# A transformer block on one core: the first block's second query/key half prepared ahead of the steps, and the weighing of a mixed step behind its first FFN piece

### What is the reference?

```python
q, k, v = jnp.split(x @ Wqkv, 3, axis=-1)            # 16 heads of 16
q, k = _apply_rope(q, k)
allowed = (dist <= 0) & (dist >= -(w - 1))           # w = 128
scores = jnp.einsum('bhqd,bhkd->bhqk', q, k) / jnp.sqrt(jnp.float32(d))
weights = jax.nn.softmax(jnp.where(allowed, scores, -jnp.inf), axis=-1)
x = _layernorm(x + jnp.einsum('bhqk,bhkd->bhqd', weights, v) @ Wout)
h = jax.nn.silu(_tlin(x, w1_w, w1_s)) * _tlin(x, w2_w, w2_s)   # 256 -> 1024
h = jax.nn.gelu(_tlin(h, h1_w, h1_s))                          # 1024 -> 1024
h = jax.nn.gelu(_tlin(h, h2_w, h2_s))                          # 1024 -> 1024
x = _layernorm(x + _tlin(h, w3_w, w3_s))                       # 1024 -> 256
```

### Which lines change?

Block 0's second half is rotated on VectorE ahead of the step loop, copied to a pair of tiles of its own (`half1_hi`, `half1_lo`, in room that the FFN uses later), and stored right behind the first half. For all halves the low part goes to a new tile `qk_lo` instead of over `rope_q`. With that VectorE's rotation no longer waits for a store (`qk_out`); ScalarE and GpSimd wait for it where they overwrite `qk_hi` and `qk_lo`. The stores of block 0's first half leave out the heads that went to `qk_s` directly. The load of `xT` for block 1 goes ahead of these stores. To make room, `h1_s` becomes the same tiles as `h0_s`, with waits at the two places where their uses meet. In a mixed step the weighing stands behind the first FFN piece; before, it stood between scores and transposes in all steps.

```diff
-        h1_s = [sb(f"h1_s{i}", [P, TB]) for i in range(2)]
+        h1_s = h0_s
...
-        qk_hi = sb("qk_hi", [P, 2, TB], F32R)
+        qk_hi, qk_lo = sb("qk_hi", [P, 2, TB], F32R), sb("qk_lo", [P, 2, TB], F32R)
...
+        half1_hi, half1_lo = sb("half1_hi", [P, 2, TB], F32R), sb("half1_lo", [P, 2, TB], F32R)
...
# SyncE: store_high, store_low
+                src = half1_hi if n == 1 else qk_hi
+                lo = 32 if n == 0 else 0
-                for rows, parts in ((slice(0, 64), slice(0, 2)), (slice(64, 128), slice(0, 3, 2))):
+                for rows, parts in ((slice(lo, 64), slice(0, 2)), (slice(64 + lo, 128), slice(0, 3, 2))):
...
-                sp.dma_start(rows_d[hf][0:64, 2], rope_q[0:64]).then_inc(qk_out, 16)
-                sp.dma_start(rows_d[hf][64:128, 1], rope_q[64:128]).then_inc(qk_out, 16)
+                src, lo = half1_lo if b == 0 and hf == 1 else qk_lo, 32 if b == 0 and hf == 0 else 0
+                for rows, part in ((slice(lo, 64), 2), (slice(64 + lo, 128), 1)):
+                    sp.dma_start(rows_d[hf][rows, part], src[rows].bitcast(F32)).then_inc(qk_out, 16)
...
# SyncE: ahead of the steps
+            sp.wait_ge(first_done, 6)
+            sp.dma_start(xT_raw[:], xT[1]).then_inc(xT_in, 16)
             store_high(0, 0)
             store_low(0, 0)
-            sp.wait_ge(first_done, 6)
-            sp.dma_start(xT_raw[:], xT[1]).then_inc(xT_in, 16)
             load_qk(0, 1)
+            store_high(0, 1)
+            store_low(0, 1)
...
-                if T == FIRST_ROPE[1] + 2:
-                    store_high(0, 1)
-                    store_low(0, 1)
+                if T == 2:
                     load_qk(0, 2)
...
# TensorE
+                b, f = divmod(T - FFN_AT, STEPS)
+                mixed = 0 <= b < NB
                 if T < STEPS * NB:
                     scores(T)
-                if LAG_WEIGH <= T < STEPS * NB + LAG_WEIGH:
+                if LAG_WEIGH <= T < STEPS * NB + LAG_WEIGH and not mixed:
                     weigh_behind(T - LAG_WEIGH)
                 if LAG_TURN <= T < STEPS * NB + LAG_TURN:
                     prob_transpose(T - LAG_TURN)
...
-                if T == FIRST_ROPE[1]:
-                    pe.wait_ge(rope_read, 3)
-                b, f = divmod(T - FFN_AT, STEPS)
-                if 0 <= b < NB:
+                if mixed:
                     for q in range(STEP_PIECES * f, STEP_PIECES * f + STEP_PIECES):
                         piece(b, q)
+                        if q == STEP_PIECES * f and LAG_WEIGH <= T < STEPS * NB + LAG_WEIGH:
+                            weigh_behind(T - LAG_WEIGH)
...
# ScalarE: qk_top, h1_copy
-                wait_count(act, qk_out, QK_STORES * n)
+                if b > 0:
+                    act.wait_ge(qk_out, QK_STORES * n)
...
-                wait_count(act, h1_out[m % 2], 16 * (KH // 2 * b + m // 2))
+                if m < 2:
+                    act.wait_ge(h0_split, KH * (b + 1))
+                else:
+                    act.wait_ge(h1_out[m % 2], 16 * (KH // 2 * b + m // 2))
...
             first_group_low(act, 1)
+            qk_top(0, 1)
...
# VectorE: rope_first, gating, and ahead of the steps
                 wait_count(dve, qk_low, n)
-                wait_count(dve, qk_out, QK_STORES * n)
...
-                wait_count(dve, h0_split, KH * b + m - 1)
+                if m < 2:
+                    wait_count(dve, h1_out[m], 16 * KH // 2 * b)
+                else:
+                    dve.wait_ge(h0_split, KH * b + m - 1)
...
+            def first_rotate(hf):
+                dve.wait_ge(first_done, 2 * hf + 1)
+                rope_first(0, hf, ps_first["A", hf])
+                dve.wait_ge(first_done, 2 * hf + 2)
+                rope_second(ps_first["B", hf])
+                dve.wait_ge(rope_read, 2 * hf + 2)
+                dve.tensor_tensor(rope_p[:, 0, :], rope_p[:, 0, :], rope_q[:, 0, :], ALU.subtract)
+                dve.tensor_tensor(rope_p[:, 1, :], rope_p[:, 1, :], rope_q[:, 1, :], ALU.add).then_inc(rope_sum, 1)
...
+            dve.tensor_tensor(qk_lo[:], rope_p[:], qk_hi[:].bitcast(F32), ALU.subtract).then_inc(qk_low, 1)
+            first_rotate(1)
...
-                if T == FIRST_ROPE[0]:
-                    dve.wait_ge(first_done, 3)
-                    rope_first(0, 1, ps_first["A", 1])
-                if T == FIRST_ROPE[1]:
-                    dve.wait_ge(first_done, 4)
-                    rope_second(ps_first["B", 1])
...
# GpSimd: qk_bottom, and ahead of the steps
-                pool.tensor_tensor(rope_q[:].bitcast(F32R), rope_p[:], qk_hi[:].bitcast(F32),
-                                   ALU.subtract).then_inc(qk_low, 1)
+                if b > 0:
+                    pool.wait_ge(qk_out, QK_STORES * n)
+                hi, lo = (half1_hi, half1_lo) if n == 1 else (qk_hi, qk_lo)
+                pool.tensor_tensor(lo[:], rope_p[:], hi[:].bitcast(F32), ALU.subtract).then_inc(qk_low, 1)
...
+            qk_bottom(0, 1)
...
-                if T == FIRST_ROPE[1]:
-                    rotate(0, 1)
...
-                if T == FIRST_ROPE[1] + 1:
-                    qk_bottom(0, 1)
```

More of the change, by code:

```diff
@@ L77 @@
 H1_LOAD = 16 * NB + 13
-FIRST_ROPE = (1, 2)
 HALVES = (slice(0, TB // 2), slice(TB // 2, TB))
@@ L331, in first_group_low @@
                 lo = SLOT * r
-                eng.dma_start(qk_s[0][lo + 32:lo + 48, 0, j].bitcast(F32), rope_q[at:at + HALF]).then_inc(qk_in[0], 16)
+                eng.dma_start(qk_s[0][lo + 32:lo + 48, 0, j].bitcast(F32), qk_lo[at:at + HALF].bitcast(F32)).then_inc(qk_in[0], 16)
                 eng.dma_start(qk_s[0][lo + 16:lo + 32, 1, j].bitcast(F32),
-                              rope_q[64 + at:64 + at + HALF]).then_inc(qk_in[0], 16)
+                              qk_lo[64 + at:64 + at + HALF].bitcast(F32)).then_inc(qk_in[0], 16)
         block = ctx.enter_context(nc.Block())
@@ L357, in store_high @@
                         sp.wait_ge(qk_in[g % NQK], qk_count(g))
-                for rows, parts in ((slice(0, 64), slice(0, 2)), (slice(64, 128), slice(0, 3, 2))):
+                lo = 32 if n == 0 else 0
+                for rows, parts in ((slice(lo, 64), slice(0, 2)), (slice(64 + lo, 128), slice(0, 3, 2))):
                     sp.dma_start(rows_d[hf][rows, parts],
-                                 qk_hi[rows].bitcast(F32).unsqueeze(1).broadcast_to([64, 2, 2, TB])
+                                 src[rows].bitcast(F32).unsqueeze(1).broadcast_to([64 - lo, 2, 2, TB])
                                  ).then_inc(qk_out, 16)
@@ L826, in qk_top @@
                 act.wait_ge(rope_sum, n + 1)
-                wait_count(act, qk_out, QK_STORES * n)
-                act.activation(qk_hi[:], rope_p[:], ACT.Copy).then_inc(qk_high, 1)
+                if b > 0:
+                    act.wait_ge(qk_out, QK_STORES * n)
+                dst = half1_hi if n == 1 else qk_hi
+                act.activation(dst[:], rope_p[:], ACT.Copy).then_inc(qk_high, 1)
             def copy_scores(T):
@@ L872, in h0_top @@
                 act.wait_ge(gate_ready, KH * b + m + 1)
+                if b == 0:
+                    act.wait_ge(qk_out, 2 * QK_STORES)
                 wait_count(act, ffn_done, UNITS * b)
@@ L947, in _ @@
                         qk_top(a, hf)
-                if T == FIRST_ROPE[1] + 1:
-                    qk_top(0, 1)
                 for j in range(SLOTS):
@@ L1121, in _ @@
             dve.tensor_tensor(s12_half[:], s1_half[:], s2_s[:], ALU.mult).then_inc(const_set, 1)
[L1122 to L1128, removed]
+            def first_rotate(hf):
[6 more added lines that the diff above has]
+                dve.tensor_tensor(rope_p[:, 1, :], rope_p[:, 1, :], rope_q[:, 1, :], ALU.add).then_inc(rope_sum, 1)
+            first_rotate(0)
             dve.tensor_scalar(take_s[:], bias_s[:], 1.0, None, ALU.is_gt)
@@ L1133, in _ @@
             dve.wait_ge(rope_sum, 1)
-            dve.tensor_tensor(rope_q[:].bitcast(F32R), rope_p[:], qk_hi[:].bitcast(F32),
-                              ALU.subtract).then_inc(qk_low, 1)
+            dve.tensor_tensor(qk_lo[:], rope_p[:], qk_hi[:].bitcast(F32), ALU.subtract).then_inc(qk_low, 1)
+            first_rotate(1)
             dve.wait_ge(const_set, 4)
```

### What does the profiler show before the change?

How to read it: one execution, slowest core, us unless ns; L and a number is a source line. 1 busy time by engine, 2 the same in 40 slices (tenths; PEclk the granted TensorE clock), 3 DMA queues, 4 the chain that set the end, 5 groups by cost and what they waited for, 6 DMA issues and landing times.

```text
span 1371.4 us, 21111 instructions
## 1 busy us (share of the span) xinstructions
PE 1295.4 (94%) x7332; PEld 1026.8 (75%) x7332; DVE 675.4 (49%) x1358; ACT 610.7 (45%) x1773; POOL 400.6 (29%) x459
## 2 busy tenths in 40 slices
PE   5668989999999999999999999999999999999997
PEld 3436668777777777777777677888888888888886
DVE  3877745855755765755755753412323223233222
ACT  2754744644644643643644642434333333333321
POOL 1653764542542542542432330400101001011000
PEclk7778999999999999999999999999999999999999
DMA  5873698687687587587589558562122121121110
GB/s 148 250 195 88 187 298 280 205 267 216 196 260 236 184 259 248 174 258 246 178 242 287 197 183 301 189 232 70 46 62 70 39 70 60 49 69 47 39 32 16
DMA packets 90011, 228.82 MB, mean 167 GB/s; under 512 B 11185, under 2 KB 20017, under 8 KB 89777
## 3 DMA queue, kind: packets, MB, share of 16 engines
q1 hardware_dynamic: 89616, 227.08, 52.9%
q10 hardware_dynamic: 288, 0.39, 0.1%
HBM read 155.34 MB, written 62.91 MB: 159 GB/s over the span
## 4 chain that ended last, share of the span: by engine, by line
PE 84%; DVE 3%; ACT 3%; DMA 3%; SPq 2%; issue 2%; POOL 2%; ACTq 0%; DVEq 0%; POOLq 0%
PE bank L714 35%; PE bank L788 26%; PE bank L774 7%; PE bank L638 4%; PE bank L651 3%; PE bank L624 3%; PE bank L549 3%; PE bank L569 1%; PE bank L558 1%; DMA qk_d<-rope_q 1%; ACT prob L845 1%; DMA wh_raw<-in_wh 1%; PE bank L608 1%; PE bank L721 1%; DMA ring_lo<-w_lo_d 0%
## 5 line engine op out<-in xcount | busy, mean ns | idle before, releaser
L714 PE MATMUL bank<-h_hi,ring_hi 128*128 128x512 f32 x512 | 206.8, 404 | 3.8 <-POOL ring_lo L1277 3.7
L788 PE MATMUL bank<-h_hi,wh_hi 128*128 128x512 f32 (+1 forms) x520 | 201.4, 387 | 0.0
L788 PE MATMUL bank<-h_lo,wh_hi 128*128 128x512 f32 (+1 forms) x520 | 201.3, 387 | 0.0
L714 PE MATMUL bank<-h_hi,ring_lo 128*128 128x512 f32 x512 | 201.1, 393 | 0.0
L1304 POOL TENSOR_TENSOR prob<-prob,inv 128x512 f32<-128x512 f32 x128 | 133.0, 1041 | 231.6 <-DVE inv L1042 231.6
L788 PE MATMUL bank<-h_hi,wh_lo 128*128 128x512 f32 (+1 forms) x520 | 200.6, 386 | 0.0
L714 PE MATMUL bank<-h_lo,ring_hi 128*128 128x512 f32 x512 | 200.4, 391 | 0.0
L845 ACT ACTIVATE prob<-merged_s,low 128x128 f32<-128x128 f32 x512 | 198.4, 398 | 0.0
L1227 DVE TENSOR_TENSOR h_lo<-h_s,h_hi 128x512 fp32r<-128x512 f32 x63 | 43.7, 693 | 287.5 <-ACT h_hi L977 287.5
L835 ACT ACTIVATE merged_s<-bank 128x256 f32<-128x256 f32 x192 | 63.2, 381 | 262.5 <-PE bank L624 262.4
L973 ACT ACTIVATE h_s<-bank,sh_s 128x512 f32<-128x512 f32 x63 | 43.5, 690 | 275.7 <-PE bank L788 275.7
(11 more groups left out here) (117 smaller groups left out, 2526.9 us busy)
## 6 DMA issues: line engine op xcount, KB each, us to landing
ring_hi<-w_hi_d SPq DMA_DIRECT2D x84, 512.0 KB, 5.1
ring_lo<-w_lo_d SPq DMA_DIRECT2D x84, 512.0 KB, 5.9
qk_s<-qk_d SPq DMA_DIRECT2D x124, 192.0 KB, 5.0
qk_d<-qk_hi SPq DMA_DIRECT2D x32, 512.0 KB, 6.2
h_d<-h_s SPq DMA_DIRECT2D x64, 256.0 KB, 5.4
h_in<-h_d SPq DMA_DIRECT2D x64, 256.0 KB, 2.7
qk_d<-rope_q SPq DMA_DIRECT2D x32, 256.0 KB, 6.2
ring_raw<-in_wffn SPq DMA_DIRECT2D x12, 512.0 KB, 6.3
```

Source lines behind the costliest of these rows:

```text
L714: mm = pe.matmul(acc[:, :], w, a, start=(first and n == 0), stop=(last and n == 2))
L788: mm = pe.matmul(acc[:, tok], w, a, start=(k == 0 and n == 0), stop=(k == KH - 1 and n == 2))
```

### How fast was the old version?

| what | value |
|---|---|
| time, median of 3 runs | 1368.59 us (1368.13 to 1373.08) |
| the profiled execution's own time | 1373.19 us |
| its span in the profile | 1371.4 us |
| TensorE matmul busy | 1295.4 us (94%) |
| VectorE busy | 675.4 us (49%) |
| ScalarE busy | 610.7 us (45%) |
| GpSimd busy | 400.6 us (29%) |
| mean DMA rate | 167 GB/s |

### Faster or slower?

The edit cost 1.4% of the run time.

The changed kernel takes 1389.14 us (median of 4 runs, 1387.23 to 1393.77) beside 1370.84 us for the kernel before on the same chip: ratio 1.0141, 95% interval 1.012 to 1.0161, so 1.4% slower. The profiled execution took 1388.65 us, its span is 1386.9 us against 1371.4.

What follows compares the result with a forecast made beforehand. It took waits on other engines as the limit until the FFN begins at about 130 us, and TensorE behind that. 1368.6 less 10.7 for the start plus 8.1 for mixed steps gave 1366 us, range 1356 to 1376.

Steps and rivals of the forecast that it cites:

- a gain of 10.7 us in the start: Before the FFN begins at about 130 us: about 10.7 us gained out of 17.0 us of TensorE waits in three rows.
- a loss of 8.1 us in the mixed steps: Mixed steps: weighing behind the first FFN piece adds 0.1 us in each of 81 steps, 8.1 us lost.
- the extra switch: Mixed steps: entering and leaving the FFN matmuls once more costs 0.1 us, as loading the small weights may hide.
- The prediction's own bound, 0.16 us for both sides: Strongest way to slower: switch costs 0.16 us times 81, 13 us, start gains only 4, 1378 us; slower by over 0.5%: 0.17.
- the 10.3 us on the merged scores: Start: TensorE's wait on merged scores, up to 10.3 us; 4 counted as gained, because VectorE, which merges, is busy.
- The 2.5 us for the keys of block 0's second half: Start: TensorE's wait for the loaded keys, 2.5 us, counted as gained whole.
- the projection's wait of 4.2 us: Start: TensorE's wait on the rotation, 4.2 us, counted as gained whole.

### Why was the prediction wrong?

Forecast was 1366 us (1356 to 1376): a gain of 10.7 us in the start, before the FFN begins, against a loss of 8.1 us in the mixed steps behind it. Measured was 1389.1 us, 1.4% slower: in the profile the start gained 2.9 us and the mixed steps lost 18.3. The main cause is the weighing's new place: with it put back, and everything else as changed, the kernel takes 1369.6 us (0.9977 of before), and moved alone into the old kernel it makes 1393.4 us (1.0153).

**The size of a switch.** The prediction saw rightly that the weighing would enter and leave the long FFN matmuls once more, and that TensorE, the limit there, had nothing to win. The step that failed is "I take 0.1 us as my estimate for the extra switch", taken because loading the small weights may hide. It did not hide: the loader stood idle for 0.36 us ahead of the weighing's weights. Entering from the FFN cost 0.10 us (0.33 us from start to start instead of 0.23), coming back 0.11 (0.34 instead of 0.23) and a little more behind that. A step that weighs became 0.24 us longer (5.96 against 5.72 us); 81 of them make up to 19.4 us instead of 8.1 (one of twelve hides it in a wait that was there before). The prediction's own bound, 0.16 us for both sides, was also too low: it read only the return from the transposes, which are whole-array matmuls like the FFN's.

**What a switch is.** Not the break of the FFN run alone. With the weighing directly behind the transposes the FFN run was whole, and a step still took 5.88 us, 0.17 more. With scores and weighing together behind the first piece the run was broken, and steps free of waits lost only 0.06 us (7.13 against 7.07). What fits the runs is the number of changes of tile shape in a step, between whole-array matmuls (FFN and transposes, 128 by 128), scores (48 rows) and weighing (128 by 32). The old order FFN, scores, weighing, transposes, FFN has three; the change has four, since the weighing no longer borders on the scores; so has the order with the weighing behind the transposes; scores and weighing together have three wherever they stand. One more change costs 0.17 us in a step that weighs one group, and the broken run 0.06 to 0.07, which gives the 0.24 of the change. The split is not exact: in a step that weighs two groups one more change costs 0.22 us with the run whole (6.15 against 5.93) and 0.23 with it broken (6.16), and the second group in a break of its own (two more changes and one more broken run) cost 0.36.

Each added change shows as a pause of the weight loads: 0.36 us ahead of the weighing's weights behind the FFN, 0.17 behind the transposes, none behind the scores. The pause of 0.41 us behind the weighing is the same before and after. The Trainium skill, TensorEngine Tiling (Array Packing), section Key Properties, says that changing the tiling mode drains TensorE. The trace agrees for changes to and from the weighing, with the numbers above; from the scores it is 0.43 to 0.44 us from start to start both to the weighing and to the transposes, so what a change behind the scores costs can't be read there. That a drain is what makes the pause is not shown by these runs, only that the pause comes and goes with the neighbour.

**A wait that the weighing had covered.** It was not foreseen that the output projection shares a bank with the values' projection at the end of the step before. The 0.57 us of weighing between them had hidden ScalarE's copy of the values; now, from 200 to 700 us, the output projection waits on it 3.4 us in 5 waits, and the turn waits 1.8 us in 5 on the rotation. With the weighing directly behind the transposes, and so between them again, neither wait is listed. In a block this is about 1.1 of the 3.8 us lost (0.77 and 0.82 less 0.24 each); the other 2.7 are the switches, eleven times 0.24. At both ends of the stage, where steps wait for other reasons, part of this was absorbed, which leaves the 18.3 us.

**The start.** Of the 10.7 us only 2.9 us came, by the first FFN matmul (129.72 to 126.84 us). The forecast added up shares of three waits. Of the 10.3 us on the merged scores it counted 4, and the wait fell by 5.4; but it is no firm reading, as in the same start with the weighing put back this wait was 9.9 us. The 2.5 us for the keys of block 0's second half and the projection's wait of 4.2 us were counted whole, and both went, but TensorE then stood 3.7 us for the keys of block 1's first half: their stores began only 1.1 us earlier (75.1 us, before 76.2). That removed waits are gained whole is the step that failed here. And a new stall came: SyncE's queue is in order, so the early stores pushed the first FFN weight loads from 36.3 to 39.9 us, and ScalarE, whose turn it was to convert them, held the scores' copies for 3.2 us, waiting for these weights. With the loads ahead of the stores and the weighing put back the kernel takes 1363.9 us (0.9942 of before), beside 1369.6 us with the weighing put back alone; the intervals just overlap, so the direction is likelier than the size.

**Left open.** From 50 to 100 us the granted clock fell from 0.81 to 0.67 (0.66 and 0.67 in the two kernels with the new start and the weighing put back, 0.72 in the one with the old start and the weighing moved). That the last of these runs the same instructions as the kernel before up to the FFN, and still shows 0.72 and not 0.81, means that part of the fall is difference between executions. TensorE's busy time there rose from 31.98 to 37.87 us for about as many matmuls. How much of the start's gain the clock took back was not tried.

### What carries over to other kernels?

Where TensorE is the limit, count the changes of tile shape in the instruction stream: keep matmuls on small tiles next to each other and whole-array ones next to each other, and price a move by what its new neighbours are, from rows where such neighbours meet. A filler in an in-order queue may be hiding another engine's latency, and a transfer issued earlier is paid by those behind it in its queue: look for both before counting a removed wait as gained.

### What did the runs show of the hardware?

One more change between whole-array tiles and the 128-by-32 tiles of the weighing made a step 0.17 to 0.22 us longer, with the FFN run whole, on a TensorE at full clock (1.00 granted, the 2.4 GHz level), with TensorE shown busy nearly all the while (97.8 of 100 us): it appears in the distance from start to start and in the idle time of the weight loads, not in the list of waits. Inside the FFN run a load of 0.19 us hides behind each matmul, and matmuls start 0.23 us apart.
